# Causal attentions in halves of eight heads, one PSUM bank each, with the two score passes interleaved

**Profile.** How to read it: one execution, slowest core, us unless ns; L and a number is a source line. 1 busy time by engine, 2 the same in 40 slices (tenths; PEclk the granted TensorE clock), 3 DMA queues, 4 the chain that set the end, 5 groups by cost and what they waited for, 6 DMA issues and landing times.

```text
span 2646.6 us, 76547 instructions
## 1 busy us (share of the span) xinstructions
PE 2209.2 (83%) x30410; PEld 1637.9 (62%) x30410; DVE 1917.4 (72%) x6077; ACT 1141.3 (43%) x2019; POOL 412.9 (16%) x706
## 2 busy tenths in 40 slices
PE   2557788988988888988988898898888898898867
PEld 1335566766666666666666676666666666666655
DVE  4464778787777878787777878777787878777444
ACT  0242544545354443544454454535444354444221
POOL 2121202112111111112120211211111111210000
PEclk9777789898989988898998989898998889898677
DMA  4000000000000000000000000000000000000000
GB/s 107 7 5 7 1 14 6 10 10 2 14 7 14 6 14 6 8 8 6 14 6 14 6 10 10 2 14 7 14 6 14 6 8 8 6 4 6 4 5 5
DMA packets 64090, 27.95 MB, mean 11 GB/s; under 512 B 32600, under 2 KB 62624, under 8 KB 63728
## 3 DMA queue, kind: packets, MB, share of 16 engines
q1 hardware_dynamic: 57120, 20.88, 3.1%
q10 hardware_dynamic: 6608, 1.92, 0.3%
HBM read 18.60 MB, written 4.19 MB: 9 GB/s over the span
## 4 chain that ended last, share of the span: by engine, by line
issue 62%; PE 15%; POOL 10%; DVE 8%; ACT 3%; SPq 1%; POOLq 0%; DMA 0%; DVEq 0%; ACTq 0%
POOL prod L574 2%; POOL rs L527 2%; PE PB L1652 2%; PE PC L1876 2%; POOL room_seg L560 1%; DVE bh L1079 1%; POOL dp L548 1%; POOL dp L552 1%; PE PB L1743 1%; PE PA L1482 1%; DVE h L759 1%; POOL ctxTB L600 1%; POOL acc L612 1%; POOL xb L582 1%; SPq L455 1%
## 5 line engine op out<-in xcount | busy, mean ns | idle before, releaser
L1876 PE MATMUL PC<-mw,room_hidden 128*128 128x128 f32 x2048 | 260.9, 281 | 1.4 <-DVE acc L1205 1.3
L1876 PEld LDWEIGHTS PC<-mw,room_hidden 128*128 128x128 f32 x2048 | 241.4, 193 | 11.7 <-issue 6.0
L1031 DVE TENSOR_REDUCE nmx<-PB 128x16 f32<-128x1024 f32 x128 | 156.5, 1223 | 72.1 <-PE PB L1688 71.6
L1357 ACT ACTIVATE room_turn<-PB 128x512 f32<-128x512 f32 x256 | 138.9, 595 | 118.3 <-PE PB L1711 117.5
L1743 PEld LDWEIGHTS PB<-Vx,room_turn 128*64 128x64 f32 x4096 | 145.4, 151 | 69.1 <-ACT room_turn L1357 42.9
L1205 DVE SCALAR_TENSOR_TENSOR acc<-PC,cwt,acc 128x128 f32<-128x128 f32 x512 | 143.8, 344 | 50.1 <-PE PC L1876 49.4
L1743 PE MATMUL PB<-Vx,room_turn 128*64 128x18 f32 x4096 | 158.2, 222 | 23.2 <-ACT room_turn L1357 23.2
L527 POOL TENSOR_TENSOR rs<-var,mhalf 128x8 f32<-128x8 f32 (+1 forms) x64 | 75.5, 1179 | 577.3 <-DVE var L867 347.2
L1414 ACT ACTIVATE room_hidden<-PC,mb 128x512 f32<-128x512 f32 x128 | 87.7, 685 | 113.0 <-PE PC L1850 112.3
L1353 ACT ACTIVATE shift<-PB 16x256 bf16<-16x256 bf16 x128 | 47.9, 374 | 201.9 <-PE PB L1694 201.4
L1701 PE MATMUL PB<-shift,pick 80*128 80x256 bf16 x512 | 81.4, 283 | 51.8 <-ACT shift L1353 51.8
(11 more groups left out here) (363 smaller groups left out, 5323.7 us busy)
## 6 DMA issues: line engine op xcount, KB each, us to landing
xin<-in_x_dram SPq DMA_DIRECT2D x16, 256.0 KB, 3.2
ctxn<-in_ctx_dram SPq DMA_DIRECT2D x16, 256.0 KB, 2.8
out_dram<-acc SPq DMA_DIRECT2D x16, 256.0 KB, 3.8
idsb<-in_itok_BxS_dram SPq DMA_DIRECT2D x32, 64.0 KB, 2.7
maskE<-in_mask_Bx1xSxS_ff_dram SPq DMA_DIRECT2D x16, 128.0 KB, 3.3
room_seg<-in_L_ffn_W_dram SPq DMA_DIRECT2D x1, 1024.0 KB, 8.1
w_in<-in_L_attn_W_in_dram SPq DMA_DIRECT2D x1, 274.0 KB, 2.8
w1m<-in_L_attn_mlp_w_dram ACTq DMA_DIRECT2D x1, 256.0 KB, 5.3
```

Of the source, the lines that this page charges most:

```text
L1031: v.tensor_reduce(nmx[:, t % 2, :], PB[:, :, :].rearrange("p k (a s) -> p (k a) s", s=S), AX.X, ALU.max, negate=True).then_inc(sig("shift_ ...
L1357: act.activation(PT[:, t % 2, q, :, :].rearrange("p a s -> p (a s)"), PB[:, q, :], ACT.Exp).then_inc(sig("PT_ready"), 1)
L1876: ins = mm(PC[:, 2, tile(t)], hid[:, e % 2, c_, tile(t)], mw2[:, 2 * e + c_, :], start=(c_ == 0), stop=(c_ == 1))
```

**Starting point.**

| what | before |
|---|---|
| time, median of 3 runs (lowest to highest) | 2650.04 us (2642.4 to 2656.5) |
| profiled execution, its own time | 2648.69 us |
| its span in the trace | 2646.6 us |
| mean granted TensorE clock | 0.881 |
| TensorE matmul busy | 2209.2 us, 83% of the span |
| VectorE busy | 1917.4 us, 72% |
| ScalarE busy | 1141.3 us, 43% |
| GpSimd busy | 412.9 us, 16% |

**Computes.**

```python
def _causal_attn(q, k, v):
    scale = 1.0 / math.sqrt(q.shape[-1])
    scores = jnp.einsum('bthd,bshd->bhts', q, k) * scale
    t = q.shape[1]
    mask = jnp.tril(jnp.ones((t, t), dtype=bool))
    scores = jnp.where(mask, scores, -jnp.inf)
    attn = jax.nn.softmax(scores, axis=-1)
    return jnp.einsum('bhts,bshd->bthd', attn, v)
...
ctx = _causal_attn(q, k, v)
...
q2 = conv_out.transpose(0, 2, 1).reshape(b, s, NUM_HEADS, HEAD_DIM)
ctx2 = _causal_attn(q2, k, v)
out = ctx2.reshape(b, s, d) @ out_w.T + out_b
```

**Patch.** A step `u` is now half a tile: eight heads, in the one bank of `PB` that belongs to `u % 2`. The mask, the maximum, the split, the turn, the copy to SBUF, the shift, the exponential, the weighing and the division are all issued per half. On TensorE the transposed scores of half `u` alternate, four heads at a time, with mask and scores of half `u + 1`, and the weighing of half `u - 1` stands ahead of the turn of half `u`. VectorE takes the maximum of half `u + 1` ahead of the division of half `u`. All twelve strings of `ORDER` are new, since chain B has more places at which it yields. Left out below are these strings and the new multiples in three waits.

```diff
@@ -32,7 +32,7 @@
-SHR = S + 16
+SHR = S + 8
...
@@ -67,12 +69,12 @@
     t = np.arange(S)
     same = b[:, None] == b[None, :]
 
-    pick = np.zeros((SHR, 4, 2, S), np.float32)
+    pick = np.zeros((SHR, 2, 2, S), np.float32)
     pick[t, :, :, t] = 1.0
     for part_ in range(2):
-        for j in range(4):
+        for m in range(2):
             for h2 in range(2):
-                pick[S + part_ * 8 + (2 * (j % 2) + j // 2) * 2 + h2, j, h2, :] = 1.0
+                pick[S + part_ * 4 + m * 2 + h2, m, h2, :] = 1.0
     return {
         "c_ident": np.eye(P, dtype=np.float32),
 
...
@@ -314,10 +316,10 @@
         mx = sb("mx", [P, 2, 2, 8])
         crc = sb("crc", [P, 2, 2 * 8])
         ccx = sb("ccx", [P, T, D])
-        nmx = sb("nmx", [P, 2, 2 * 8])
-        rc = sb("rc", [P, 2, 2 * 8])
-        shs = sb("shs", [P, 2, 2, 2, 8], bf16)
-        pick = sb("pick", [SHR, 4, P], bf16)
+        nmx = sb("nmx", [P, 2, 8])
+        rc = sb("rc", [P, 2, 8])
+        shs = sb("shs", [P, 2, 2, 2, 4], bf16)
+        pick = sb("pick", [SHR, 2, P], bf16)
         shift = sb("shift", [SHR, 2, 4 * S], bf16)
         cx = sb("cx", [P, T, D])
         cxT = sb("cxT", [P, NB, S + 2])
@@ -1024,34 +1026,41 @@
                     if r == 0:
                         values(Vx, vb_par, PB[:, 0, :], "v_ps", i + 1, "v_ready")
 
-                def top(k, t):
-
-                    n_ = (i * 2 + k) * T + t
-                    v.wait_ge(sig("s_ps"), n_ * 4 + 4)
-                    v.tensor_reduce(nmx[:, t % 2, :], PB[:, :, :].rearrange("p k (a s) -> p (k a) s", s=S),
-                                    AX.X, ALU.max, negate=True).then_inc(sig("shift_step"), 1)
+                def top(n_):
+
+                    q = n_ % 2
+                    v.wait_ge(sig("s_ps"), 2 * n_ + 2)
+                    v.tensor_reduce(nmx[:, q, :], PB[:, q, :].rearrange("p (a s) -> p a s", s=S), AX.X, ALU.max,
+                                    negate=True).then_inc(sig("shift_step"), 1)
                     v.wait_ge(sig("shift_step"), 3 * n_ + 1)
-                    nm = nmx[:, t % 2, :].rearrange("p (m c h) -> p c m h", c=2, h=2)
-                    hi = shs[:, t % 2, :, 0, :].rearrange("p c (m h) -> p c m h", h=2)
-                    lo = shs[:, t % 2, :, 1, :].rearrange("p c (m h) -> p c m h", h=2)
+                    nm = nmx[:, q, :].rearrange("p (m c h) -> p c m h", c=2, h=2)
+                    hi = shs[:, q, :, 0, :].rearrange("p c (m h) -> p c m h", h=2)
+                    lo = shs[:, q, :, 1, :].rearrange("p c (m h) -> p c m h", h=2)
                     v.tensor_copy(hi, nm).then_inc(sig("shift_step"), 1)
                     v.wait_ge(sig("shift_step"), 3 * n_ + 2)
                     v.tensor_tensor(lo, nm, hi, ALU.subtract).then_inc(sig("shift_step"), 1)
 
                 def attend(k):
-                    for t in range(T):
-                        n_ = (i * 2 + k) * T + t
-                        yield f"B{k}4"
-                        top(k, t)
+
+                    base = (i * 2 + k) * 2 * T
+                    yield f"B{k}4"
+                    top(2 * 0 + base)
+                    for u_ in range(2 * T):
+                        n_ = base + u_
+                        t, q = u_ // 2, u_ % 2
+                        if u_ + 1 < 2 * T:
+                            yield f"B{k}4"
+                            top(n_ + 1)
                         yield f"B{k}6"
                         v.wait_ge(sig("pv_ps"), n_ + 1)
-                        if k == 0 and t == 0 and not first(i):
+                        if k == 0 and u_ == 0 and not first(i):
                             v.wait_ge(sig("cxo_ps"), i * 2 - 1)
-                        pv = PB[:, 0, 0:16 * (HD + 1)].rearrange("p (a d) -> p a d", d=HD + 1)
-                        v.reciprocal(rc[:, t % 2, :], pv[:, :, HD]).then_inc(sig("cx_step"), 1)
+                        pv = PB[:, q, 0:8 * (HD + 1)].rearrange("p (m a d) -> p m a d", m=2, d=HD + 1)
+                        r8 = rc[:, q, :].rearrange("p (m a) -> p m a", m=2)
+                        v.reciprocal(r8, pv[:, :, :, HD]).then_inc(sig("cx_step"), 1)
                         v.wait_ge(sig("cx_step"), 2 * n_ + 1)
-                        v.tensor_tensor(cx[:, t, :].rearrange("p (a d) -> p a d", d=HD), pv[:, :, 0:HD],
-                                        rc[:, t % 2, :].unsqueeze(2).broadcast_to([P, 16, HD]), ALU.mult).then_inc(sig("cx_step"), 1)
+                        v.tensor_tensor(cx[:, t, :].rearrange("p (m q a d) -> p q m a d", m=2, q=2, d=HD)[:, q], pv[:, :, :, 0:HD],
+                                        r8.unsqueeze(3).broadcast_to([P, 2, 4, HD]), ALU.mult).then_inc(sig("cx_step"), 1)
 
                 yield from attend(0)
                 for r in range(2):
@@ -1346,16 +1355,17 @@
                             transposed(augT[:, t], what, PB[:, 1 - t % 2, :], "augT_ps", (i * 2 + k) * T + t + 1, "augT_ready")
 
                 def attend(k):
-                    for t in range(T):
-                        n_ = (i * 2 + k) * T + t
+
+                    for u_ in range(2 * T):
+                        n_ = (i * 2 + k) * 2 * T + u_
+                        t, q = u_ // 2, u_ % 2
                         yield f"B{k}4"
                         act.wait_ge(sig("shT_ps"), n_ + 1)
-                        act.activation(shift[S:SHR, t % 2, :], PB[S:SHR, 0, 0:2 * S].bitcast(bf16), ACT.Copy).then_inc(sig("shift_ready"), 1)
+                        act.activation(shift[S:SHR, q, :], PB[S:SHR, q, 0:2 * S].bitcast(bf16), ACT.Copy).then_inc(sig("shift_ready"), 1)
                         yield f"B{k}5"
-                        for q in range(2):
-                            act.wait_ge(sig("sT_ps"), 4 * n_ + q + 3)
-                            act.activation(PT[:, t % 2, q, :, :].rearrange("p a s -> p (a s)"), PB[:, q, :],
-                                           ACT.Exp).then_inc(sig("PT_ready"), 1)
+                        act.wait_ge(sig("sT_ps"), 2 * n_ + 2)
+                        act.activation(PT[:, t % 2, q, :, :].rearrange("p a s -> p (a s)"), PB[:, q, :],
+                                       ACT.Exp).then_inc(sig("PT_ready"), 1)
 
                 yield from prepare(0, 2)
                 yield from attend(0)
@@ -1642,7 +1652,7 @@
                 for t in range(T):
                     pe.wait_ge(sig("fh_ready"), i * 4 + t + 1)
                     if t == 0 and not first(i):
-                        pe.wait_ge(sig("cx_step"), i * 16)
+                        pe.wait_ge(sig("cx_step"), i * 32)
                     ins = tr(PB[:, 0, tile(t)], fh[:, t, :], ident[:, :])
                 ins.then_inc(sig("fhT_ps"), 1)
                 yield "B02"
@@ -1668,59 +1678,94 @@
 
                 def attend(k):
 
-                    for t in range(T):
-                        n_ = (i * 2 + k) * T + t
-                        yield f"B{k}4"
-                        if t == 0:
-                            pe.wait_ge(sig("augT_ready"), (i * 2 + k) * T + T)
-                        else:
-                            pe.wait_ge(sig("cx_step"), 2 * n_)
-                        for q in range(2):
-                            mm(PB[:, q, :], identb[:, :], causalb[:, :].unsqueeze(1).broadcast_to([P, 8, S]),
-                               start=True, stop=False, skip_group_check=True)
-                        for j in range(4):
-                            rows_ = slice(32 * j, 32 * j + 32)
-                            if j >= 2:
-                                pe.wait_ge(sig("s_ps"), n_ * 4 + j - 1)
-                            for c_ in range(4):
+                    base = (i * 2 + k) * 2 * T
+
+                    def seen(u_):
+
+                        q = u_ % 2
+                        if u_ >= 2:
+                            pe.wait_ge(sig("cx_step"), 2 * (base + u_) - 2)
+                        mm(PB[:, q, :], identb[:, :], causalb[:, :].unsqueeze(1).broadcast_to([P, 8, S]), start=True, stop=False,
+                           skip_group_check=True)
+
+                    def scores(u_, m):
+
+                        t, q = u_ // 2, u_ % 2
+                        rows_ = slice(64 * m + 32 * q, 64 * m + 32 * q + 32)
+                        if m:
+                            pe.wait_ge(sig("s_ps"), 2 * (base + u_) + 1)
+                        for c_ in range(4):
+                            for b in range(2):
+                                at = (4 * m + c_) * S
+                                ins = mm(PB[S * b:S * b + S, q, at:at + S], augT[rows_, t, 0, c_, S * b:S * b + S],
+                                         augT[rows_, t, 1, c_, S * b:S * b + S], start=False, stop=True, skip_group_check=True)
+                        ins.then_inc(sig("s_ps"), 1)
+
+                    def turned(u_, m):
+
+                        t, q = u_ // 2, u_ % 2
+                        rows_ = slice(64 * m + 32 * q, 64 * m + 32 * q + 32)
+                        if m:
```

(103 more changed lines are left out.)

**After the run.** Change in run time: +8.1%.

| what | before | after |
|---|---|---|
| time, median (lowest to highest) | 2652.04 us (2642.4 to 2656.5) | 2866.51 us (2861.12 to 2872.55) |
| ratio to before, 95% interval | | 1.0815 (1.0773 to 1.0856) |
| span of the profiled execution | 2646.6 us | 2869.5 us |
| mean granted TensorE clock | 0.881 | 0.809 |
| time at half clock: 2 x span x (1 - clock) | 630 us | 1096 us |

The account below looks back on a forecast made before the run. TensorE was taken to set the pace, matmuls busy 213.81 of 240 us of the loop, VectorE close behind. The sum was 2650 - 60 (hidden waits) + 35 (VectorE work) = 2625 us, range 2555 to 2700 us.

Parts of the forecast that it names:

- waits of TensorE that the halves hide: TensorE's gaps in the loop: work of the neighbouring half fills waits of 91.6 us together; 60 us taken as hidden.
- work that they add on VectorE: VectorE, chain B: about 0.8 us more for each of 128 tiles, some 105 us busy, of which 35 us reach the end.
- the change leaves the matmuls of chain B as they are: TensorE, chain B: matmuls unchanged apart from 256 more small transposes; no cost for them in the sum.
- waits for the shift, the exponential and the split maximum: TensorE's waits that the change can hide: 51.8, 23.2 and 16.6 us, together 91.6 us; some stay, now twice as often.
- 105 us of added operations: VectorE: split maximum 0.15 us, product, copy, subtraction and reciprocal; about 0.8 us a tile for 128 tiles.
- A third of the 105 us: VectorE's added work: most falls where VectorE is idle, since TensorE is fuller; 35 us reach the end.
- The strongest rival named for a slower kernel, VectorE's queue: VectorE at about 83% delivers other chains' inputs late; only 30 us hidden, 2690 us; chance of slower by over 0.5%: 0.30.

**Why the prediction was wrong.**

Forecast were 2625 us, from waits of TensorE that the halves hide (-60 us) and work that they add on VectorE (+35 us). Measured were 2866.51 us against 2652.04 us. The sum had no term for TensorE's clock and none for more time in TensorE's own products, and these two are the loss.

**The main cause: TensorE's clock, about 136 us.** The prediction's sum took the clock for given, without a reason. The kernel before spends about 630 us at half clock, the kernel after 1096 us. Most of the new time at half clock is one stretch in most turns of the loop, 44.3 us long where it was 10.3 us; both begin over the same products of chain A, the first layer. Three comparisons show that the clock is a cause. Two turns of the kernel after with the same instructions take 167.23 us at a clock of 0.82 and 155.86 us at 0.92. With the sixteen one-column products of each turn (the sums of squares of the gate) widened to 128 columns, a change that saves no work, the kernel after fell by 120 us to 2746.97 us while the same edit made the kernel before 18 us slower. And with the products with `w_out` computed twice, pure extra work, it fell by 65 us to 2801.75 us. Between the two widened kernels, whose clocks are 0.865 and 0.869, 78.2 us are left of 214.5 us.

What in the new order keeps the clock low stays open. With two neighbouring steps of TensorE exchanged, so that wide products stood together behind `w_out`, the kernel after still took 2859.42 us: the clock came back there and fell again 3.4 us later. Nor is each loss of clock a matter of halves: with `w_out` computed twice the kernel before took 89 us more, and its time at half clock rose from 630 to 825 us.

**The step that failed in the sum: "the change leaves the matmuls of chain B as they are".** It put the cost on TensorE at nothing. The number of these products stays but for 256 transposes, but their time doesn't. At full clock, from start to start, a tile before took 0.54 us for the mask, 0.72 us for the scores, 0.54 us for the shift, 0.71 us for the transposed scores and 1.04 us for the weighing; two transposes take 0.21 us, and the sum is 3.76 us. (From start to start means until the next step begins.) This is the timeline of TensorE before:

```profile
1230.65 0.61 PE L1701 MATMUL PB<-shift,pick 80*128 80x256 bf16 x4 [0.47 <-ACT shift L1353]
1231.19 0.78 PE L1711 MATMUL PB<-room_keys 32*64 32x64 f16 x32
1231.90 1.07 PE L1473 MATMUL PC<-ident,caug 128*128 128x128 f16 x16
...
1233.81 1.11 PE L1743 MATMUL PB<-Vx,room_turn 128*64 128x18 f32 x32
1234.85 1.12 PE L1529 MATMUL PA<-room_seg,after 128*128 128x512 f32 x2
...
1236.63 0.61 PE L1679 MATMUL PB<-causalb,identb 128*128 128x512 bf16 x2
1237.17 0.80 PE L1688 MATMUL PB<-room_keys 32*64 32x64 f16 x32
1237.89 0.18 PE L1535 MATMUL PA<-identb 128*128 128x1 bf16 x1
```

And after, for one half:

```profile
1270.22 0.65 PE L1728 MATMUL PB<-Vx,room_turn 128*64 128x18 f32 x16
1270.79 0.28 PE L1747 MATMUL PB<-identb,shs 128*8 128x128 bf16 x2
1271.00 2.05 PE L1921 MATMUL PC<-mw,room_hidden 128*128 128x128 f32 x16
1272.89 0.38 PE L1753 MATMUL PB<-shift,pick 72*128 72x256 bf16 x2
1273.20 0.31 PE L1714 MATMUL PB<-room_keys 32*64 32x64 f16 x8
1273.44 0.39 PE L1688 MATMUL PB<-causalb,identb 128*128 128x512 bf16 x1
...
1274.13 0.31 PE L1700 MATMUL PB<-room_keys 32*64 32x64 f16 x8
1274.38 0.39 PE L1893 MATMUL PC<-bhh,mw1h 128*128 128x512 f16 x1
```

Weighing 0.57 us, transposes 0.21 us, shift 0.31 us, and mask with both passes 1.18 us (1273.20 to 1274.38) make 2.27 us, and two halves 4.54 us: 0.78 us more for a tile, 100 us for 128 tiles. Half of it (0.39 us) is in mask and scores, 0.21 us in the second pair of transposes. In its weight loads TensorE stops ahead of the score products, and with halves it comes to these places twice as often. These are the stops in the widened kernel after, and behind them those in the widened kernel before (line, what ended them, us in total, times, longest; "issue" where the profile shows nothing that was waited for):

```profile
PEld PB L1700 <- issue: 69.7, 256, 0.6
PEld PB L1714 <- issue: 61.0, 256, 0.4
PEld PB L1700 <- PE PB L1700: 10.3, 59, 0.2
```

```profile
PEld PB L1688 <- issue: 61.5, 128, 0.8
PEld PB L1711 <- issue: 31.4, 128, 0.4
```

With the smaller waits for TensorE's own results (5.6 us after, 4.7 and 3.1 us before) they are 146.6 us against 100.7 us: 45.9 us more, about what 0.39 us make for 128 tiles (50 us). Only 8 us of that are waits for TensorE's own results. That the stops make up the 0.39 us is read from this and wasn't tried by itself. Between the two widened kernels TensorE's busy time differs by 129 us; the 29 us over the 100 us are not traced. The 42 us more at half clock may be some 13 us of them, an estimate from the 0.32 us for each us that is worked out below.

**The hidden waits: right in size, partly by luck.** Of 91.6 us of waits for the shift, the exponential and the split maximum 60 us were to be hidden. 34.1 us of them went, and 57.5 us remain. TensorE's whole idle time still fell by 58 us (by 53.8 us between the widened kernels), since waits that were not in the sum fell too: the one for chain B's input `fh` from 34.8 to 8.2 us.

**VectorE: its work was priced right, and the cost to the end isn't seen.** 105 us of added operations were forecast, and the five groups (the maximum, its copy and subtraction, the reciprocal and the product behind it) rose by 107.8 us (from 271.5 to 379.3 us). The engine's busy time rose by 57.2 us only: two groups of chain A got 26.0 us cheaper, and operations overlap. A third of the 105 us was let through to the end. But TensorE's waits for VectorE, added up, fell from 234.6 to 164.2 us, so nothing points to such a cost. The strongest rival named for a slower kernel, VectorE's queue, is not what happened.

So where the clocks are nearly alike the sum is -54 us of idle time and +129 us of work on TensorE: slower already by 75 us in the profiled executions. The clock nearly tripled it. The halves and the new order of the steps weren't tried apart, so the 75 us are those of both. An order alone can cost that much: with two neighbouring steps of TensorE exchanged in the kernel before it took 2732.16 us in one run, 74 us more, and TensorE's idle time grew by 66.7 us.

What the clock costs is read from the two turns with the same instructions: they differ by 11.4 us in time and by 35.2 us in half-clock time (61.4 and 26.2 us), which is 0.32 us for each us, so 149 us for the 466 us more at half clock. The Trainium skill, on its page "TensorE: Matmul & The Clock Gate", under "HAM oscillation — how this bites in real kernels", tells of a kernel whose clock falls back between bursts of matmuls and puts its price at half of the throttled time. By that rule the 466 us would cost 233 us, an estimate; in this kernel's trace the price is less. Its steps take less than twice as long at half clock: sixteen weighings 0.98 us from start to start (1186.86 to 1187.84 us) where they take 0.57 us at full clock, and eight scores 0.35 us (1191.12 to 1191.47 us) where they take 0.24 us.

**What to carry to other kernels.**

When TensorE is the limit, splitting its steps to hide waits is paid on TensorE itself: add up its pieces from start to start in the timeline, also those whose count stays. Look in the trace for stretches of half clock before reordering, and look for them again after it: here the clock cost 136 us, more than every wait that the reordering hid. A few products made wider are a cheap test of whether the clock is at fault, if the same edit is made in the kernel before as well. And read what a run lost: two exchanged steps cost the kernel before 74 us, of which TensorE's waits were most.

**What the runs showed of the hardware that was not expected.**

- A TensorE that is busy isn't a TensorE at full clock: over 44.3 us its matmuls were busy for 42.89 us and the granted clock was 0.51. What it ran there were products of 1, 18, 64, 128, 256 and 512 columns from all three chains.
- The same sequence of instructions takes different times: 167.2 us and 155.9 us a turn in one execution of the kernel after, and 168.1 and 159.5 us in turns one after the other with two letters exchanged.
- Added work can make a kernel faster (`w_out` twice: 65 us) or slower by much more than its own time (the same addition in the kernel before: 89 us, where 20 to 60 us were expected). The time at half clock fell by 301 us in the first and rose by 195 us in the second.
- A product of 128 columns costs hardly more than one of a single column where the loads of fp32 weights fill the time: sixteen gate products took 3.96 us with 128 columns and 3.75 us with one, both at half clock, and their weight loads 3.66 and 3.67 us of it.
